# Adaptive attention with a mixture of experts: row maxima split before their transposition, normalised rows on another engine

## The diff under test

The maxima `mx` (tokens on partitions, 2 x 16 values each) are negated and split in three bf16 parts by VectorE where they lie, before they are transposed. One bf16 product by chunk with an identity turns all 48 rows at once, and ScalarE copies them to `nm`. TensorE's `max_t` moves from i = 16 to i = 17, behind the routing counts, and `SLOT_USES` has the two uses of bank 1 in that order. The normalised rows `xn` are made by GpSimd right after the inverse root, and no longer by VectorE at i = 18.

```diff
-             ("y", -1), ("u", 0), ("v", 1), ("maxT", 1), ("rt", -1), ("vT", 2))
+             ("y", -1), ("u", 0), ("v", 1), ("rt", -1), ("maxT", 1), ("vT", 2))
...
-        nm = sb_attention("nm", [H, 3, S], BF16)
-        nrest = sb_attention("nrest", [H, S])
+        nparts = sb_attention("nparts", [P, C, 3, H], BF16)
+        nrest = sb_attention("nrest", [P, C, H])
+        nm = sb_attention("nm", [3 * H, S], BF16)
...
 # SyncE, max_rows
-                sp.wait_ge(n3_ready, met)
+                sp.wait_ge(drained[BANK["maxT"]], met)
...
-                    sp.dma_start(qst[p][KS + n:KS + n + 1, :, :], nm[:, n, :]).then_inc(nm_in, 16)
+                    sp.dma_start(qst[p][KS + n:KS + n + 1, :, :], nm[n * H:(n + 1) * H, :]).then_inc(nm_in, 16)
...
 # GpSimd, called after inverse_root
+            def norm_x(t, p):
+
+                met = ahead(pool, t + 1)
+                freed = ahead(pool, t)
+                pool.wait_ge(const_ready, CONSTANTS)
+                pool.wait_ge(rstd_ready, met)
+                pool.wait_ge(xT_hi_ready, freed)
+                for c in range(C):
+                    pool.tensor_scalar(xn[:, c, :], xs[:, c, :], mv[:, c, 0:1], rstd[:, c:c + 1],
+                                       ALU.subtract, ALU.mult).then_inc(xn_ready, 1)
...
 # ScalarE
+            def ev_max(t, p):
+                b = BANK["maxT"]
+                act.wait_ge(nm_in, (t * 48).value)
+                act.wait_ge(filled[b], uses("maxT", t).value)
+                act.activation(nm[:, :], gen[b][0:3 * H, 0:S], ACT.Copy).then_inc(drained[b], 1)
...
+                    if i == 17 and has(s, 1):
+                        ev_max(s + 1, 1 - p)
...
 # VectorE, minus_max
-                dve.tensor_scalar(nm[:, 0, :], ps, -1.0, None, ALU.mult).then_inc(n1_ready, 1)
+                if not (t.i is None and t.first == 0):
+                    dve.wait_ge(filled[BANK["maxT"]], uses("maxT", t - 1).value)
+                dve.wait_ge(s_drained, (t * H + H).value)
+                dve.tensor_scalar(nparts[:, :, 0, :], mx[:, :, :], -1.0, None, ALU.mult).then_inc(n1_ready, 1)
...
-                dve.scalar_tensor_tensor(out=nrest[:, :], in0=ps, scalar=-1.0, in1=nm[:, 0, :],
-                                         op0=ALU.mult, op1=ALU.subtract).then_inc(drained[b], 1)
+                dve.scalar_tensor_tensor(out=nrest[:, :, :], in0=mx[:, :, :], scalar=-1.0, in1=nparts[:, :, 0, :],
+                                         op0=ALU.mult, op1=ALU.subtract).then_inc(n2_ready, 1)
...
-                dve.tensor_copy(nm[:, 1, :], nrest[:, :]).then_inc(n2_ready, 1)
...
-                dve.tensor_tensor(nm[:, 2, :], nrest[:, :], nm[:, 1, :], ALU.subtract).then_inc(n3_ready, 1)
+                dve.tensor_copy(nparts[:, :, 1, :], nrest[:, :, :]).then_inc(n2_ready, 1)
...
+                dve.tensor_tensor(nparts[:, :, 2, :], nrest[:, :, :], nparts[:, :, 1, :], ALU.subtract)\
+                    .then_inc(n3_ready, 1)
...
 # VectorE, slot: minus_max, its rest and its small part now stand together at i == 15; norm_x is gone
-                    if i == 18 and has(s, 3):
-                        norm_x(s + 3, 1 - p)
...
-                    if i == 18 and has(s, 3):
-                        norm_x_rest(s + 3, 1 - p)
...
 # TensorE, max_t
-                pe.wait_ge(s_drained, (t * H + H).value)
-                for c in range(C):
-                    ins = pe.transpose(gen[b][0:H, c * P:(c + 1) * P], mx[:, c, :], ident[:, :])
+                pe.wait_ge(n3_ready, (t + 1).value)
+                for c in range(C):
+                    ins = pe.matmul(gen[b][0:3 * H, c * P:(c + 1) * P],
+                                    nparts[:, c, :, :].rearrange("p n h -> p (n h)"), ident_bf[:, :],
+                                    start=True, stop=True)
...
-                    if i == 16 and has(s, 1):
-                        max_t(s + 1, 1 - p)
                     if i == 17 and has(s, -1):
                         r_counts(s - 1, 1 - p)
+                    if i == 17 and has(s, 1):
+                        max_t(s + 1, 1 - p)
```

More of the change, by code:

```diff
@@ L138, in adaln_moe @@
         before = sb("before", [P, P], BF16)
+        ident_bf = sb("ident_bf", [P, P], BF16)
         ones = sb("ones", [P, P], BF16)
@@ L310, in adaln_moe @@
         n3_ready = sem("n3_ready")
+        ident_bf_ready = sem("ident_bf_ready")
         nm_in = sem("nm_in")
@@ L456, in max_rows @@
             def max_rows(t, p):
-                met = ahead(sp, t + 1)
+                met = ahead(sp, uses("maxT", t))
                 sp.wait_ge(const_ready, CONSTANTS)
-                sp.wait_ge(n3_ready, met)
+                sp.wait_ge(drained[BANK["maxT"]], met)
                 sp.wait_ge(t_filled, ((t - 1) * H).value)
                 for n in range(3):
-                    sp.dma_start(qst[p][KS + n:KS + n + 1, :, :], nm[:, n, :]).then_inc(nm_in, 16)
+                    sp.dma_start(qst[p][KS + n:KS + n + 1, :, :], nm[n * H:(n + 1) * H, :]).then_inc(nm_in, 16)
             def store_y(t, p):
@@ L605, in pro @@
                     inverse_root(t)
+                    norm_x(t, 0)
                 for t, p in ((Count(0), 0), (Count(1), 1)):
@@ L609, in pro @@
                 inverse_root(Count(2))
+                norm_x(Count(2), 0)
             def slot(s, p):
@@ L617, in slot @@
                     inverse_root(s + 3)
+                    norm_x(s + 3, 0)
                 if has(s, -1):
@@ L811, in pro @@
                         ev_v(t, p)
+                ev_max(Count(0), 0)
             def split_high(s, j, n):
@@ L910, in _ @@
             dve.wait_ge(const_ready, CONSTANTS)
+            dve.wait_ge(ident_ready, 1)
+            dve.tensor_copy(ident_bf[:, :], ident[:, :]).then_inc(ident_bf_ready, 1)
             dve.tensor_copy(expert_no[:, :], expert_no_i[:, :]).then_inc(numbers_ready, 1)
@@ L978, in norm_var @@
                 dve.tensor_scalar(var[:, :], mv[:, :, 1], 1e-5, None, ALU.add).then_inc(var_ready, 1)
[L980 to L989, removed]
             def norm(t, p):
@@ L993, in norm @@
                 norm_var(t, p)
-                norm_x(t, p)
-                norm_x_rest(t, p)
             def ev_xT_low(t, p):
@@ L1020, in minus_max @@
             def minus_max(t, p):
[L1022 to L1025, removed]
-                dve.tensor_scalar(nm[:, 0, :], ps, -1.0, None, ALU.mult).then_inc(n1_ready, 1)
+                if not (t.i is None and t.first == 0):
+                    dve.wait_ge(filled[BANK["maxT"]], uses("maxT", t - 1).value)
+                dve.wait_ge(s_drained, (t * H + H).value)
+                dve.tensor_scalar(nparts[:, :, 0, :], mx[:, :, :], -1.0, None, ALU.mult).then_inc(n1_ready, 1)
             def minus_max_rest(t, p):
-                b = BANK["maxT"]
-                ps = gen[b][0:H, 0:S]
                 dve.wait_ge(n1_ready, (t + 1).value)
-                dve.scalar_tensor_tensor(out=nrest[:, :], in0=ps, scalar=-1.0, in1=nm[:, 0, :],
-                                         op0=ALU.mult, op1=ALU.subtract).then_inc(drained[b], 1)
+                dve.scalar_tensor_tensor(out=nrest[:, :, :], in0=mx[:, :, :], scalar=-1.0, in1=nparts[:, :, 0, :],
+                                         op0=ALU.mult, op1=ALU.subtract).then_inc(n2_ready, 1)
             def minus_max_small(t, p):
-                dve.wait_ge(drained[BANK["maxT"]], uses("maxT", t).value)
-                dve.tensor_copy(nm[:, 1, :], nrest[:, :]).then_inc(n2_ready, 1)
-                dve.wait_ge(n2_ready, (t + 1).value)
-                dve.tensor_tensor(nm[:, 2, :], nrest[:, :], nm[:, 1, :], ALU.subtract).then_inc(n3_ready, 1)
+                dve.wait_ge(n2_ready, (t * 2 + 1).value)
+                dve.tensor_copy(nparts[:, :, 1, :], nrest[:, :, :]).then_inc(n2_ready, 1)
+                dve.wait_ge(n2_ready, (t * 2 + 2).value)
+                dve.tensor_tensor(nparts[:, :, 2, :], nrest[:, :, :], nparts[:, :, 1, :], ALU.subtract)\
+                    .then_inc(n3_ready, 1)
             def normalise(t, p, c):
@@ L1176, in pro @@
                 norm_var(Count(1), 1)
-                norm_x(Count(1), 1)
-                norm_x_rest(Count(1), 1)
                 rest(Count(0), 0, "q", WQ, qparts, qrest, q1_ready, q3_ready)
@@ L1227, in slot @@
                         minus_max(s + 1, 1 - p)
+                        minus_max_rest(s + 1, 1 - p)
+                        minus_max_small(s + 1, 1 - p)
                     if i == 15 and has(s, -1):
@@ L1230, in slot @@
                         weigh(s - 1, 1 - p)
-                    if i == 15 and has(s, 1):
-                        minus_max_rest(s + 1, 1 - p)
                     if i == 15 and has(s, -1):
                         weigh_first(s - 1, 1 - p)
-                    if i == 15 and has(s, 1):
-                        minus_max_small(s + 1, 1 - p)
                     if i == 16 and has(s, -1):
@@ L1535, in pro @@
                     scores(Count(0), 0, h)
```

(1 more changed line is left out.)

## The computation

```
x1 = layernorm(x * s1)                        # s1, s2: halves of cond
q, k = (x1 @ Wq.T) * q_dc, (x1 @ Wk.T) * k_dc
v    = (x1 @ Wv.T) * v_dc * s2
a    = softmax(q k^T / 4) @ v                 # per head
y    = (a @ Ww.T) * w_dc + (v @ Wu.T) * u_dc
top2 = top_k(clip(y @ Wr), 2); weights = softmax(top2)
out  = x + sum over the 2 experts of weight * W2(silu(W1 y) * W3 y)   # capacity 2560 per expert
```

## Where the time went without the edit

| | before |
|---|---|
| time, median of 3 runs | 2186.35 us |
| the profiled execution's own time | 2186.27 us |
| its span in the trace | 2184.4 us |
| PE busy | 2070.1 us (95%) |
| DVE busy | 1635.9 us (75%) |
| ACT busy | 1284.3 us (59%) |
| POOL busy | 954.0 us (44%) |
| chain that ended last: PE, DVE, ACT, issue | 86%, 5%, 3%, 3% |
| in the 400 us from 300 to 700: PE, DVE, ACT, POOL busy | 384.3, 324.4, 238.7, 150.4 us |

### One profiled run, no edit

How to read it: one execution, slowest core, us unless ns; L and a number is a source line. 1 busy time by engine, 2 the same in 40 slices (tenths; PEclk the granted TensorE clock), 3 DMA queues, 4 the chain that set the end, 5 groups by cost and what they waited for, 6 DMA issues and landing times.

```text
span 2184.4 us, 50685 instructions
## 1 busy us (share of the span) xinstructions
PE 2070.1 (95%) x17484; PEld 1853.8 (85%) x17484; DVE 1635.9 (75%) x3337; ACT 1284.3 (59%) x2168; POOL 954.0 (44%) x916
## 2 busy tenths in 40 slices
PE   4799999999999998499999999999999999999998
PEld 3577777777776776399999999999999999999998
DVE  6688888888888886377777777777777777777775
ACT  1356566656556555266666666666666666666664
POOL 4134333333333342255555544455555545445552
PEclk9799999999999999699999999999999999999999
DMA  2457665666655563112411411413214133132110
GB/s 75 125 134 129 134 132 130 128 128 134 133 129 134 122 134 118 73 30 32 139 29 33 144 29 25 140 29 93 81 31 143 31 83 85 29 82 82 29 21 3
DMA packets 151103, 192.11 MB, mean 88 GB/s; under 512 B 35528, under 2 KB 132558, under 8 KB 149008
## 3 DMA queue, kind: packets, MB, share of 16 engines
q1 hardware_dynamic: 107296, 110.23, 22.5%
q0 software_dynamic: 43760, 81.27, 14.9%
HBM read 306.40 MB, written 60.85 MB: 168 GB/s over the span
## 4 chain that ended last, share of the span: by engine, by line
PE 86%; DVE 5%; ACT 3%; issue 3%; DMA 1%; SPq 1%; POOL 1%; DVEq 0%; ACTq 0%; POOLq 0%
PE bank L1406 21%; PE bank L1408 21%; PE bank L1407 21%; PE bank L1474 5%; PE bank L1413 5%; PE bank L1462 3%; PE bank L1445 3%; DVE mx L1017 2%; PE bank L1401 2%; PE bank L1585 1%; PE bank L1511 1%; ACT probs L770 1%; PE bank L1484 1%; DVE xT_lo L1001 1%; DMA kst<-parts_rows 1%
## 5 line engine op out<-in xcount | busy, mean ns | idle before, releaser
L1406 PE MATMUL bank<-xeT_hi,w_lo 128*128 128x256 f32 x2272 | 644.0, 283 | 6.4 <-DVE hid L1272 4.9
L1408 PE MATMUL bank<-xeT_hi,w_hi 128*128 128x256 f32 x2272 | 643.5, 283 | 0.0
L1407 PE MATMUL bank<-xeT_lo,w_hi 128*128 128x256 f32 x2272 | 643.0, 283 | 0.0
L1257 DVE TENSOR_TENSOR w_lo<-w_raw,w_hi 128x1024 fp32r<-128x1024 f32 x426 | 514.1, 1221 | 161.9 <-ACT w_hi L822 152.1
L822 ACT ACTIVATE w_hi<-w_raw 128x1024 fp32r<-128x1024 f32 x426 | 439.9, 1050 | 9.3 <-DMA w_raw<-in_L_ffn_W,weight_now 9.3
L1406 PEld LDWEIGHTS bank<-xeT_hi,w_lo 128*128 128x128 f32 x2272 | 433.8, 191 | 7.0 <-DVE hid L1272 5.1
L1407 PEld LDWEIGHTS bank<-xeT_lo,w_hi 128*128 128x128 f32 x2272 | 433.7, 191 | 0.0
L1408 PEld LDWEIGHTS bank<-xeT_hi,w_hi 128*128 128x128 f32 x2272 | 433.6, 191 | 0.0
L770 ACT ACTIVATE probs<-bank 128x512 f32<-128x512 f32 x512 | 297.3, 605 | 217.5 <-PE bank L1462 217.3
L1017 DVE TENSOR_REDUCE mx<-bank 128x2 f32<-128x512 f32 x512 | 342.9, 688 | 64.8 <-PE bank L1445 51.6
L1406 PE MATMUL bank<-w_hi,hid_lo 128*128 128x256 f32 x1136 | 326.9, 288 | 0.0
(11 more groups left out here) (187 smaller groups left out, 3528.3 us busy)
## 6 DMA issues: line engine op xcount, KB each, us to landing
kst<-parts_rows SPq DMA_DIRECT2D x384, 64.0 KB, 2.7
parts_rows<-qparts SPq DMA_DIRECT2D x32, 384.0 KB, 3.3
parts_rows<-kparts SPq DMA_DIRECT2D x32, 384.0 KB, 2.7
qst<-parts_rows SPq DMA_DIRECT2D x64, 192.0 KB, 3.0
x_tok<-in_x SPq DMA_DIRECT2D x32, 256.0 KB, 5.6
out_x<-x_tok SPq DMA_DIRECT2D x32, 256.0 KB, 6.5
qst<-parts_rows SPq DMA_DIRECT2D x64, 128.0 KB, 3.2
y_rows<-y_tok SPq DMA_DIRECT2D x32, 256.0 KB, 2.2
```

The source lines that it names most:

```text
L1257: dve.tensor_tensor(piece(w_lo[b], n), piece(w_raw[b], n), piece(w_hi[b], n), ALU.subtract)\
L1406: pe.matmul(dst, st_lo, mv_hi, start=start, stop=False)
L1407: pe.matmul(dst, st_hi, mv_lo, start=False, stop=False)
L1408: return pe.matmul(dst, st_hi, mv_hi, start=False, stop=stop)
```

## Expected

TensorE was taken to bound the attention slots (PE busy in 95% of the span). 0.53 us in each of 30 slots, 16 us, less 3 us for VectorE's earlier start, gave 2199 us, range 2184 to 2209.

## Measured

Run time went up by 2.3%.

| | before | after |
|---|---|---|
| time, median | 2186.35 us | 2235.74 us (5 runs, 2233.49 to 2238.07) |
| ratio of after to before | | 1.0226, interval 1.0212 to 1.024 |
| the profiled execution's span | 2184.4 us | 2234.0 us |
| PE, DVE, ACT, POOL busy | 2070.1, 1635.9, 1284.3, 954.0 us | 2073.7, 1617.1, 1297.5, 1034.8 us |
| one slot, from routing counts to routing counts, shortest of the full ones | 25.28 us | 26.25 us, and 26.32 in most slots without a transfer wait |

The change makes the kernel 49.4 us slower. The work of TensorE is the same (2070.1 and 2073.7 us busy); it waits longer. VectorE has 18.8 us less to do, and none of that is seen in the time. This is the page after, its totals and the chain that ended last (shares of the span, by engine and by line).

A forecast was written before the change was run, and what follows sets the result against it.

The forecast's parts named there:

- Swapping the two uses of bank 1 makes TensorE wait for `pos`: Routing counts: max_t waits until pos drains bank 1; 0.78 us more less 0.25 us won, 0.53 us a slot, 16 us.
- From the counts to the next shifted score 0.84 us: Was 0.06 us; now counts 0.21, base additions 0.26, pos 0.17, two hand-overs near 0.04 each, two bf16 products 0.12 us.
- the 0.25 us to be won ahead of the counts: At i = 16 the removed transposition's weight load idled 0.35 us for VectorE's last maximum; 0.25 us of it counted as won.
- Behind it nothing absorbs a delay: After the new wait, shifted scores, last exponential (0.60 us) and values follow one another in the chain, so the delay stays.
- VectorE loses 1.6 us a slot that TensorE isn't waiting for; 3 us come back: Two 0.41 us normalisations go, three operations become short; 3 us taken off for an earlier start of the next slot's maxima.
- ScalarE's copy falls into its wait for TensorE: ScalarE's added copy of the maxima, about 0.4 us, was to fall into time it spends waiting for TensorE.
- The strongest way to the other side: VectorE's 1.6 us shorten early-slot waits for maxima and projections' rests by 0.8 us: 2178 us; chance of faster 0.16.

The follow-up runs named there:

- the maxima part alone: The changed kernel with the normalised rows made on VectorE again at i = 18, as before: 2254.52 us, ratio 1.0294.

## Review

### Why the prediction was wrong

The prediction said slower, by an order of two uses of one bank, and that is the main cause; but it gave 2199 us with a range up to 2209, and the kernel took 2235.74 us. The main cause of the rise of 49.4 us: the transposition of the maxima stands behind the routing counts on the same PSUM bank, so that TensorE waits 0.8 us in each slot until VectorE's `pos`, which turns the counts into places, has read them. That makes a slot 1.02 us longer, some 30 us in all. The other 20 us are waits for the second half of the stack load (the operands of the last eight heads' scores), which SyncE issues behind the rows made from the maxima: 21.5 us over the whole trace, where it was 1.7 us. With the maxima on the other bank and ahead of the counts, and all else as changed, the kernel took 2200.76 us beside 2191.04 us for the one before (1.0043 instead of 1.0226).

- *Swapping the two uses of bank 1 makes TensorE wait for `pos`.* Right, and the largest term. Its size was not: 0.53 us a slot and 16 us were predicted; a slot without a transfer wait went from 25.30 to 26.32 us, 1.02 us, 30 us in 29 slots. With the maxima on the other bank it was 25.68 us, and 0.33 us of that is a wait that the other bank brings, so the order of the two uses accounts for 0.97 of the 1.02 us.
- *From the counts to the next shifted score 0.84 us.* It is 1.25 us. The base additions start 0.46 us behind the counts and not 0.25, as two operations of the routing weights (0.17 and 0.16 us) now come between, where the kernel before had done the first of them already; the hand-over from `pos` took 0.12 and not 0.04 us, and the two bf16 products up to the next weight load 0.22 and not 0.12 us. Of the 0.25 us to be won ahead of the counts 0.17 us came (1.19 less 1.02).
- *Behind it nothing absorbs a delay.* Right, but the step stopped at TensorE, and the waits for transfers stand in the sum at nothing. This is the step that failed most, 20 of the 37 us between forecast and time; 14 are the size of the first step. The delay was followed along the matmuls, and not into what else starts from the transposition: the copy, then three transfers of its rows, then nine of the stack load stand in one queue in order. The last of the nine was issued 7.9 to 8.0 us behind the counts instead of 6.7 to 6.8. TensorE needs it later by about the same 1.2 us, but the load, which had been there in time in all but three slots, now came too late in 19. With the three transfers of the rows made one, and nothing else touched, the last load was issued 0.5 to 0.6 us sooner, the waits for it over the whole trace fell from 21.5 to 9.9 us, and the kernel took 2221.15 us beside 2188.6 us (1.014). With the transposition moved behind the next projection instead, the rows left 0.8 us later, TensorE waited 95.3 us for the load, and the kernel took 2320.38 us.
- *VectorE loses 1.6 us a slot that TensorE isn't waiting for; 3 us come back.* That it brings nothing is right. The durations taken away are 1.26 us a slot and not 1.6: 0.82 us of normalisation, and 0.44 us of the split, which takes 1.07 us on all partitions where it took 1.51 us. VectorE's busy time, which counts overlapping operations once, fell by only 18.8 us, 0.6 us a slot. No run shows the 3 us: with the normalisation alone moved to GpSimd the shortest slot stayed at 25.29 us, and the kernel took 2199.6 us beside 2191.04 us (1.0036), with 11.9 us of waits for the stack load over the whole trace instead of 1.7 us. A third of the split's time, 0.32 us, is there only while GpSimd's two 1.22 us instructions run: without them it takes 0.75 us.
- *ScalarE's copy falls into its wait for TensorE.* Right for TensorE: 0.38 us, behind 1.23 us of idle time. But the copy stands on the way to the queue, where the rows leave 0.52 us after it begins.
- *The strongest way to the other side, VectorE's shorter queue outweighing the new wait.* No run shows any of it; 0.8 us less of VectorE's work left the shortest slot as it was.

The Trainium skill's page "SBUF — State Buffer" says in its section "Who interferes with whom" that the port pair which VectorE and GpSimd share is locked, not divided: a VectorE operation in a two-port mode is held until the GpSimd instruction that has the pair ends. Which operations ran in such a mode no trace here shows. The first operation of the split agrees. It takes 0.18 us by itself, and it ended 0.04 us past the end of GpSimd's first normalisation in each of the 29 slots in which the two met, also in the one in which it had begun 0.08 us later against it (the rows of that slot, then those of a usual one; each of GpSimd's two normalisations takes 1.22 us):

```profile
102.12 2.44 POOL L601 TENSOR_SCALAR xn<-xs,mv,rstd 128x256 f32<-128x256 f32 x2 [0.17 <-issue]
...
103.06 0.32 DVE L1040 TENSOR_SCALAR nparts<-mx 128x32 bf16<-128x32 f32 x1
```

```profile
401.19 2.45 POOL L601 TENSOR_SCALAR xn<-xs,mv,rstd 128x256 f32<-128x256 f32 x2 [0.17 <-issue]
...
402.04 0.40 DVE L1040 TENSOR_SCALAR nparts<-mx 128x32 bf16<-128x32 f32 x1
```

The cast does not agree: it ran from 402.73 to 402.99, inside GpSimd's second normalisation (402.41 to 403.64), took 0.26 us where it takes 0.18 us by itself, and did not wait for its end.

What stays open: why the last of the stack loads takes longer to land. Before, 5.5 to 5.9 us from its issue were enough in all but three slots; in the changed kernel 5.8 to 7.6 us were needed in most slots, with the same transfers issued behind it. One thing that did move against the load is GpSimd's four scatters of the routing entries: in one slot before, the first was issued at 435.45 beside a load issued from 434.40 on, and in the changed kernel at 434.08 beside a load from 434.41 on. No run moved them alone. Neither was it tried why the normalisation alone on GpSimd brings waits for the stack load (6.4 us in 600, with the issue some 0.1 us later), while putting it back on VectorE in the changed kernel made more of them (24.6 instead of 16.4 us).

### What to carry to other kernels

When two uses of a shared bank or buffer change places, price the new order as a round trip: the reader's whole queue ahead of the operation that drains the bank counts, not only that operation. Then follow each product of the delayed instruction, above all into a queue that issues transfers in order, and compare the moment at which the last transfer behind it lands with the moment at which it is needed, both in the new kernel: here both moved by about 1.2 us, the load still had 5.5 to 5.7 us, and it now took up to 7.6 us. If a small operand must go through such a queue, one transfer instead of three can be worth more than the engine work that the change saves.

### What was unexpected of the hardware

- A short VectorE operation beside a GpSimd instruction on SBUF data took 0.40 us instead of 0.18 us, a cast 0.26 instead of 0.18 us, the subtraction of two tensors 0.19 us in both. GpSimd's 128x256 normalisation takes 1.22 us, VectorE's took 0.41 us.
- The median landing of a 64 KB stack transfer where the trace could match it is 2.5 us, but the last of the nine landed 5.8 to 7.6 us after its issue in the slots that waited, and mostly 6 to 9 us in the kernel that issued it 0.8 us later still. In this stretch a 256 KB store, a 256 KB load and four scatters of the routing entries are on the way too.
- After a wait of 4.3 us for a transfer TensorE's granted clock was 0.51 for the matmuls that followed, which took 3.07 us instead of 1.73 us: a long wait cost more than its own length.
- With the maxima part alone the kernel's five runs went from 2238 to 2258 us, while the one with the other bank stayed within 2 us. The trace kept of the former is that of its fastest run, so what the slower ones waited for isn't shown.
